# Three pairs looked up by TensorE instead of four, in a float32 recommendation tower

## The diff under test

Pair 6 is gathered instead of looked up, so that 17 pairs are gathered and fields 13 and 17 come from DMA. The kept pairs become 1, 3, 5, 6 and 7, 8, 9, 10, where they were 1, 3, 5, 7 and 8 to 11. The pairs come in the order 0, 2, 1, 4, 3, 5, 6, ... and pairs 7 to 11 are turned 1 to 4 steps ahead of their first unit instead of 5. The ids are laid out on the host so that each partition's are contiguous, and those of the first two gathered pairs are loaded by a DMA of their own. The first 32 gathers are issued with no small memset between them, where it was 8. One-hot tiles are handed to TensorE one by one instead of two by two, all of them ahead of step 2, and the warm-up is 14 matmuls instead of 17.

```diff
-ONE_HOT_PAIRS = (0, 2, 4, 6)
-ONE_HOT_FIELDS = (0, 1, 3, 4, 7, 12, 13, 17)
+ONE_HOT_PAIRS = (0, 2, 4)
+ONE_HOT_FIELDS = (0, 1, 3, 4, 7, 12)
-KEPT = ((1, 3, 5, 7), (8, 9, 10, 11))
+KEPT = ((1, 3, 5, 6), (7, 8, 9, 10))
-COMES = (0, 2, 1, 4, 3, 6, 5) + tuple(range(7, NP))
-EARLY_JOBS = {0: [("look", 0), ("look", 2), ("turn", 1)], 2: [("look", 4)], 5: [("turn", 3)], 9: [("look", 6)],
-              15: [("turn", 5)]}
+COMES = (0, 2, 1, 4, 3) + tuple(range(5, NP))
+EARLY_JOBS = {0: [("look", 0), ("look", 2), ("turn", 1)], 2: [("look", 4)], 4: [("turn", 3)], 9: [("turn", 5)],
+              14: [("turn", 6)]}
+LEADS = {7: 1, 8: 1, 9: 2, 10: 3, 11: 4}
-WARM_UP = 17
+WARM_UP = 14
-TK_STEP = 2
-TK_STEPS = TK // TK_STEP
-ROWS_AT = {0: [(n, i) for n in range(2) for i in range(TK_STEPS)] + [(2, 0), (2, 1), (2, 2)], 1: [(2, 3)],
-           3: [(3, 0)], 5: [(3, 1)], 6: [(3, 2)], 8: [(3, 3)]}
+ROWS_AT = {0: [(n, k) for n in range(2) for k in range(TK)] + [(2, k) for k in range(6)], 1: [(2, 6), (2, 7)]}
-CLOSE_GATHERS = 8
+CLOSE_GATHERS = 32
+FIRST_IDS = 2 * 2
-        jobs_at[FIRST[k] - LEAD].append(("turn", k))
+        jobs_at[FIRST[k] - LEADS.get(k, LEAD)].append(("turn", k))
-        ids_sb = sb("ids_sb", [P, BT, F], I32)
+        ids_sb = sb("ids_sb", [P, 2 * len(GATHERED), BT], I32)
-            pool.wait_ge(ids_loaded, 16)
+            pool.wait_ge(first_ids_loaded, 16)
...
+                if 2 * n == FIRST_IDS:
+                    pool.wait_ge(ids_loaded, 16)
...
-                        bass.IndirectOffsetOnAxis(ap=ids_sb[:, bt, f:f + 1], axis=0),
+                        bass.IndirectOffsetOnAxis(ap=ids_sb[:, 2 * n + h, bt:bt + 1], axis=0),
+            act.dma_start(ids_sb[:, 0:FIRST_IDS, :], ids[:, 0:FIRST_IDS, :]).then_inc(first_ids_loaded, 16)
             act.dma_start(numbers[:], row_numbers).then_inc(numbers_loaded, 16)
-            act.dma_start(ids_sb[:], ids.rearrange("(t p) f -> p t f", p=P)).then_inc(ids_loaded, 16)
+            act.dma_start(ids_sb[:, FIRST_IDS:, :], ids[:, FIRST_IDS:, :]).then_inc(ids_loaded, 16)
...
-                for k in range(TK_STEP * step, TK_STEP * step + TK_STEP):
-                    ins = dve.tensor_scalar(one_hot[:, :, k, :], ids_all[:, 2 * n:2 * n + 2, :],
-                                            numbers[:, k:k + 1], None, ALU.is_equal)
-                ins.then_inc(one_hot_made, 1)
+                dve.tensor_scalar(one_hot[:, :, k, :], ids_all[:, 2 * n:2 * n + 2, :],
+                                  numbers[:, k:k + 1], None, ALU.is_equal).then_inc(one_hot_made, 1)
...
-                    if k % TK_STEP == 0:
-                        pe.wait_ge(one_hot_made, TK_STEPS * n + k // TK_STEP + 1)
+                    pe.wait_ge(one_hot_made, TK * n + k + 1)
```

More of the change, by code:

```diff
@@ L334, in dlrm_tower @@
         out_ps = t_ps[0:1, :]
+        first_ids_loaded = sem("first_ids_loaded")
         ids_loaded = sem("ids_loaded")
@@ L581, in _, with make_rows @@
                 dve.memset(selector[D * n:D * n + D, 30 + n:31 + n], 1.0).then_inc(selector_ready, 1)
-            def make_rows(n, step):
-                if n == 0 and step == 0:
+            def make_rows(n, k):
+                if n == 0 and k == 0:
                     dve.wait_ge(numbers_loaded, 16)
-                if step == 0:
+                if k == 0:
                     dve.wait_ge(looked_loaded[n], 32)
-                if n > 0 and step < TK_STEPS - 1:
-                    dve.wait_ge(one_hot_used, (TK_STEPS - 1) * (n - 1) + step + 1)
+                if n > 0 and k < TK - 1:
+                    dve.wait_ge(one_hot_used, (TK - 1) * (n - 1) + k + 1)
                 elif n > 0:
                     dve.wait_ge(turned, TURN_SEQ["look", LOOKS[n - 1]] + 1)
-                for k in range(TK_STEP * step, TK_STEP * step + TK_STEP):
-                    ins = dve.tensor_scalar(one_hot[:, :, k, :], ids_all[:, 2 * n:2 * n + 2, :],
-                                            numbers[:, k:k + 1], None, ALU.is_equal)
-                ins.then_inc(one_hot_made, 1)
+                dve.tensor_scalar(one_hot[:, :, k, :], ids_all[:, 2 * n:2 * n + 2, :],
+                                  numbers[:, k:k + 1], None, ALU.is_equal).then_inc(one_hot_made, 1)
             def add_partial(job):
@@ L639, in _ @@
             for s in range(STEPS):
-                for n, step in ROWS_AT.get(s, ()):
-                    make_rows(n, step)
+                for n, k in ROWS_AT.get(s, ()):
+                    make_rows(n, k)
                 for job in JOBS_AT[s]:
@@ L664, in look_up @@
                         ins.then_inc(turned, 1)
-                    elif k % TK_STEP == TK_STEP - 1:
+                    else:
                         ins.then_inc(one_hot_used, 1)
@@ L873 @@
     arrays = {
-        "in_ids": a["ids"],
+        "in_ids": np.ascontiguousarray(a["ids"][:, [ORDER[2 * k + h] for k in GATHERED for h in range(2)]]
+                                       .reshape(BT, P, -1).transpose(1, 2, 0)),
         "in_ids_one_hot": np.ascontiguousarray(a["ids"][:, ONE_HOT_FIELDS].T),
```

## The computation

```python
e = jnp.stack([tbl_0[ids[:, 0]], ..., tbl_39[ids[:, 39]]], axis=1)   # 512 x 40 x 64
i_idx, j_idx = np.triu_indices(40, k=1)
viW = jnp.einsum('bpd,pde->bpe', e[:, i_idx, :], W)                  # W: 780 x 64 x 64
z = jnp.einsum('bpe,bpe->bp', viW, e[:, j_idx, :])
h = jnp.concatenate([z, dense_ctx], axis=1)
h = jnp.maximum(h @ W_top1 + b_top1, 0.0)
h = jnp.maximum(h @ W_top2 + b_top2, 0.0)
y = h @ W_top3
```

## Where the time went without the edit

| what | before |
|---|---|
| median of 3 runs | 344.88 us (344.62 to 344.93) |
| profiled execution, its own time | 343.92 us |
| span of its records | 341.7 us |
| TensorE busy | 331.0 us (97%) |
| VectorE busy | 261.8 us (77%) |
| ScalarE busy | 221.0 us (65%) |
| GpSimd busy | 203.6 us (60%) |
| chain that ended last, share on TensorE | 90% |
| mean granted TensorE clock | 0.995 |

### One profiled run, no edit

One profiled execution on the slowest core, in us unless ns is written; L12 is line 12 of the kernel. 1 busy time (PEld: TensorE's weight loads), 2 busy tenths in 40 slices (PEclk: granted clock), 3 DMA queues, 4 the chain that ended last, 5 costly groups with the idle time before them and its releaser, 6 DMA issues.

```text
span 341.7 us, 5846 instructions
## 1 busy us (share of the span) xinstructions
PE 331.0 (97%) x1606; PEld 114.4 (33%) x1606; DVE 261.8 (77%) x247; ACT 221.0 (65%) x1595; POOL 203.6 (60%) x343
## 2 busy tenths in 40 slices
PE   7999999997799899999999999999999999999997
PEld 7333233331233233332333333233333333322342
DVE  3963967783778698988878798999998998989230
ACT  1010300300389999998996898897795779999432
POOL 2788888888667765654465352788886334484000
PEclk9999999999899999999999999999999999999999
DMA  6951132331313151725050120302202010000000
GB/s 211 377 204 23 36 104 51 86 86 23 81 22 110 22 145 47 263 81 170 12 172 17 26 94 12 102 14 72 73 12 66 0 33 1 0 3 0 0 3 0
DMA packets 12754, 24.36 MB, mean 71 GB/s; under 512 B 4001, under 2 KB 4001, under 8 KB 12594
## 3 DMA queue, kind: packets, MB, share of 16 engines
q1 hardware_dynamic: 7954, 19.70, 17.0%
q0 software_dynamic: 4096, 4.20, 6.3%
q10 hardware_dynamic: 672, 0.09, 0.2%
HBM read 23.98 MB, written 0.00 MB: 70 GB/s over the span
## 4 chain that ended last, share of the span: by engine, by line
PE 90%; DMA 3%; POOL 2%; issue 2%; DVE 2%; ACT 0%; ACTq 0%; DVEq 0%
PE y_ps L732 33%; PE y_ps L721 21%; PE z_ps L756 17%; PE t_ps L699 4%; PE y_ps L773 3%; PE t_ps L680 2%; POOL kept L504 2%; PE y_ps L808 2%; PE t_ps L661 2%; PE z_ps L661 2%; DMA ids_sb<-in_ids 2%; DMA kept<-in_tbl,ids_sb 2%; PE y_ps L738 1%; DVE prod L629 1%; PE t_ps L814 1%
## 5 line engine op out<-in xcount | busy, mean ns | idle before, releaser
L548 ACT ACTIVATE row_prod<-row_prod 128x64 f32<-128x64 f32 x768 | 183.7, 242 | 18.6 <-DVE row_prod L615 18.4
L629 DVE TENSOR_TENSOR prod<-y_ps,x 128x1024 f32<-128x1024 f32 x118 | 140.6, 1217 | 35.4 <-PE y_ps L732 25.5
L548 ACT ACTIVATION_READ_ACCUMULATOR row_prod<-row_prod 128x1 f32 x768 | 144.7, 188 | 0.0
L732 PE MATMUL y_ps<-x,w_sb 64*128 64x512 f32 x472 | 123.9, 621 | 4.4 <-issue 2.6
L615 DVE TENSOR_TENSOR row_prod<-y_ps,kept 128x1024 f32<-128x1024 f32 x72 | 87.1, 1217 | 13.8 <-PE y_ps L721 12.0
L504 POOL DMA_INDIRECT rows<-in_tbl,ids_sb x64 | 61.0, 953 | 53.0 <-PE y_ps L732 25.7
L504 POOL DMA_INDIRECT kept<-in_tbl,ids_sb x64 | 63.8, 996 | 26.7 <-issue 11.2
L721 PE MATMUL y_ps<-w_rows_sb,x 64*128 64x512 f32 x288 | 77.6, 622 | 2.0 <-DVE row_prod L615 1.8
L471 POOL TENSOR_TENSOR row_prod<-row_prod 128x512 f32<-128x512 f32 (+4 forms) x80 | 48.5, 607 | 29.3 <-DVE row_prod L615 24.2
L732 PEld LDWEIGHTS y_ps<-x,w_sb 64*128 64x128 f32 x472 | 40.2, 186 | 74.2 <-issue 42.5
L756 PE MATMUL z_ps<-prod,selector 128*32 128x512 f32 x492 | 59.9, 601 | 0.0
(11 more groups left out here) (48 smaller groups left out, 113.6 us busy)
## 6 DMA issues: line engine op xcount, KB each, us to landing
w_sb<-in_w_units SPq DMA_DIRECT2D x16, 512.0 KB
w_rows_sb<-in_w_rows SPq DMA_DIRECT2D x18, 256.0 KB
x<-in_ids_one_hot SPq DMA_DIRECT2D x8, 256.0 KB, 4.4
table<-in_small_tables SPq DMA_DIRECT2D x8, 256.0 KB
w_sb<-in_w SPq DMA_DIRECT2D x1, 1792.0 KB
kept<-in_tbl,ids_sb POOLq DMA_INDIRECT x64
rows<-in_tbl,ids_sb POOLq DMA_INDIRECT x64
w_sb<-in_w SPq DMA_DIRECT2D x1, 512.0 KB
```

The costliest lines, as they stand in the source:

```text
L548: ins = act.activation(own, own, ACT.Copy, accum_out=z_rows[:, bt, column:column + 1])
L629: dve.tensor_tensor(prod[:, at:at + 2, :], y_ps[:, s % Y_SLOTS], leaf, ALU.mult).then_inc(prod_ready, 1)
L732: ins = pe.matmul(y_ps[:, slot, h, :], w_sb[own, c % W_SLOTS, at:at + P], x[own, m, :], start=True, stop=True)
```

## Measured

Slower: a run takes 8.3% more time than it did.

The change makes the kernel slower: 373.10 us median (372.11 to 373.73, 10 runs) against 344.69 us before, a ratio of 1.0826 with a 95% interval of 1.0804 to 1.0848, or 28.4 us. The profiled execution took 373.56 us, its records span 371.7 us.

What follows compares the result with a forecast made beforehand. TensorE was taken to bound the kernel, busy 331.0 of 341.7 us. Sum: 344.88 - 6.4 (look) - 1.2 (start) - 0.4 (one-hot tiles) + 0.7 (gather waits) = 337.6 us, range 335.3 to 340.8 us.

Steps and rivals of the forecast that it cites:

- follow each other by 1.32 us: GpSimd's gathers: spacing read from the profile before, on which 32 gathers from near 3.5 us would be issued by about 46 us.
- strongest way to the slower side: Gathers without pauses go no faster, pair 6 lands at about 55 us, pairs 7 to 9 stop TensorE: 346 us.
- The look removed: TensorE's look of pair 6, 7.09 us, goes and a turn of 0.66 us comes: -6.4 us, all on the path.
- The earlier start: Kernel start: with one one-hot tile and 14 warm-up matmuls the first look begins near 7.3, not 8.52 us: -1.2 us.
- The 0.4 us that TensorE had waited for VectorE: Pair 6's one-hot tiles go from VectorE, so TensorE no longer loses time to them: -0.4 us.
- The gathers landing just in time: Pair 6 lands near 48 to 50 us, TensorE's turn at about 48.4; waits of 0 to 2 us, likeliest 0.7.
- the 5.54 us that was read before: Gathers: landing time after the last one's issue, under the table loads, read from the profile before.

## Looking back

### Why the prediction was wrong

The prediction was 337.6 us, faster with a chance of 0.95; the kernel took 373.1 us.

**The main cause.** The change takes the pauses (a small memset on GpSimd and the wait for it) away from between gathers 9 to 32, so that GpSimd starts one every 1.30 us on average instead of every 1.56 us. The semaphore updates by which TensorE tells of its work then pile up, and between 38 and 73 us they get through only every 4.2 to 8.4 us, until the gathers stop. ScalarE's copy of a look that TensorE had ended at 38.6 us began at 72.89 us, VectorE's product of a multiply ended at 39.6 us began at 72.94, and TensorE stood for 34.0 us waiting for that copy. That the missing pauses do it is shown from both sides: taken out of the kernel before as its only change, they cost 24.3 us (370.8 us against 346.5 for the kernel before on the same chip); put back into the kernel after, with everything else kept, the time fell to 356.5 us and the hole was gone. Halving the number of TensorE's updates in the looks instead changed nothing (374.1 us).

**The step that failed.** The prediction let the gathers "follow each other by 1.32 us" for 32 gathers and asked only when they would land. That issuing gathers acts on the other engines was not among its terms: the missing pauses stood in its sum at nothing, and the kernel before with them missing measured 24.3 us. Its strongest way to the slower side (346 us) was again about landing times. There was a sign in the trace of before that it didn't weigh: TensorE had turned pair 9 by 86.3 us and ScalarE copied it at 90.17 us, after a wait that no engine's instruction ended. VectorE's products of multiplies that TensorE had ended at 72 to 87 us began late there by 7.5 us in all.

```profile
85.66 0.66 PE L680 MATMUL t_ps<-ident,kept 128*128 128x128 f32 x4
90.17 0.60 ACT L519 ACTIVATE x<-t_ps 128x512 f32<-128x512 f32 x1 [15.45 <-remote]
```

**The look removed: right as work, not as time.** A look of 7.09 us went and a turn of 0.66 us came, so 6.4 us of work. TensorE's busy time fell by 5.1 us, with matmuls at the lower clock included. With the pauses back it did not fall at all: 331.0 us, as before the change, at a mean granted clock of 0.971 instead of 0.995 (with pauses from the 17th gather on it was 326.5 us).

**The earlier start: the direction was right, the size is not certain.** The prediction had the first look begin 1.2 us earlier, at about 7.3 us. It began at 7.37 instead of 8.52 us, and turn 1 1.4 us earlier. But in two other executions with the start of the kernel before the first look began at 7.81 and 7.76 us, and in four others with the new start at 7.48 to 7.88 us, so that part of the 1.2 us is scatter. The 0.4 us that TensorE had waited for VectorE near 37 us, which the prediction took off as well, were gone in the trace with the pauses back.

**The gathers landing just in time: about right, by two errors that cancel.** The prediction had them start near 3.5 us, with 32 issued by about 46 us and pair 6 landed at 48 to 50 us. They started at 5.04 us and were issued by 46.6 us, and the last increment recorded for pair 6 came at 47.8 us: sooner after the last issue than the 5.54 us that was read before. Whether TensorE would have waited for them (0.7 us was set for it) is hidden behind the hole. With pauses from the ninth gather on, pair 5 cost it 2.86 us and pair 6 3.43 us, at 43.49 and 54.09 us; those are slower gathers than the prediction was about.

**How the rest adds up.** With the pauses back, the kernel was still 9.9 us slower than before. Its trace has TensorE idle for 23.8 us, where it was 10.7 before: in its first 130 us 6.3 us of that are waits for gathered pairs, 9.9 us waits that the profile puts down to VectorE, behind late updates, and 2.9 us waits without a named cause. Against them the work saved by the look brought nothing, as said above. So TensorE's idle time is 13.1 us longer and its busy time the same, in one execution of each kernel; how much of the lost 6.4 us of work is the clock's was not tested by itself.

**What stays open.** Why a gather holds an update back was not shown. The trace gives the order and the times of arrival, not the path. The Trainium skill, "DMA: Bandwidth & Descriptors", section "Why a DMA increments its semaphore by 16 and not by 1", says that for a DMA issued by GpSimd all 16 engines post their increment. The kernel waits for 128 increments of eight gathers, which agrees; how many engines post them no run here shows. They could share a way with TensorE's updates. One sign points there: of the 128 increments of each pair whose gathers started between 15.8 and 58.6 us the trace after the change keeps 20 to 34, and in the kernel whose memsets were three times as wide, from the ninth gather on, 100 to 117 of each pair from 16.4 to 70.1 us. That can as well be a limit of the recording, and no run separates the increments from the rest of what issuing a gather does. Nor was it tried why the same 1.44 us between gathers made VectorE start late by 7.5 us in all before the change, and by 20.1 us after it with the pauses put back. In the kernel before, the distances are steadily 1.44 us only from the 26th gather on (46 us), and the first start over 1 us late follows a multiply ended at 78.5 us; after the change with the pauses back they are so from the 15th on (27 us), and that start follows a multiply ended at 49.0 us. That fits a backlog that needs time to build up. Other differences between these two kernels (one more pair gathered before the first gather that waits for TensorE, the layout of the ids) were not run by themselves either.

### What to carry to other kernels

A small, seemingly useless instruction between DMA issues can be what keeps the issuing engine from blocking the others: before removing it, look in the trace for waits that end long after their releaser did, with no engine named. When several engines stop at once and go on together, compare the end of the work waited for with the start of the waiter, and ask which engine kept running in between. And these gathers had two limits that must be met together: a rate above which they delay TensorE's updates (here one gather in something between 1.66 and 1.44 us, if it lasts), and a rate below which their rows come late (at 1.66 us TensorE waited 19.1 us for gathered pairs after the change, 9.5 us before it); replacing a 7 us look by eight more gathers spends the budget that is short.

### What the runs showed of the hardware

- Semaphore updates of TensorE were recorded in program order and up to 34 us late, while TensorE went on computing until it needed an answer to them. With indirect DMAs of 128 rows of 256 bytes started every 1.33 to 1.25 us up to 46.6 us, and every 1.44 us from there on, one update came through every 4.2 to 8.4 us between 38 and 73 us; started every 1.66 us, none was late.
- Only TensorE's updates were seen late. In the kernel after the change with its pauses back, TensorE's ran up to some us behind between 49 and 88 us (a multiply ended at 70.65 was recorded at 75.16 us), while the four of VectorE's products that are recorded there stand within 0.012 us of an end. After the change itself, a copy that ScalarE ended at 28.54 us was recorded at 28.55.
- The delay builds up and lasts. After the change the first look's copy by ScalarE came at once (14.51 us, look over at 14.46), the second 5.2 us late (26.51, over at 21.3), the third 34 us late. With 32 gathers unpaused, memsets between the later ones did not end it; with 16 they brought it down, but the late starts of VectorE went on to 75 us. With 32 it ended 3 to 4 us after the last gather was issued (69.68 to 72.89 us after the change; 59.83 to 63.73 us in the kernel before without pauses).
- DMA traffic was low all through it (19 to 28 GB/s, DMA share 0.11 to 0.15), so that in this case bandwidth told nothing of the stall.
